# Three layer normalisations of an attention stage moved off VectorE, and a row buffer in DRAM dropped

## The chip, the cores and the metric

The kernel runs on one core of a Trainium2 chip. The metric is the device time of one execution in microseconds (us), the median of several runs.

## What is computed

x has shape (16, 512, 256) in float32. The reference is two sandwiches around a residual:

```
x = x + LN( attn( LN(x) ) )      # attn(h) = h + W_out · softmax(q k / 4) v + b_out,  q, k, v = W_qkv · (LN(h)·gamma + beta) + b_qkv
x = x + LN( moe( LN(x) ) )       # 8 experts of width 512, the best 2 by softmax, silu(gate)·up, down
```

LN is (x - mean) / sqrt(var + 1e-5) over the 256 columns. There are 16 heads of 16 columns. What matters here are the four LN of the attention part, numbered as in the kernel: y = LN(x) is normalisation 1; z = LN(y), the one inside `attn`, follows from the same mean and variance; a = LN(y + attention output + bias) is normalisation 3, and x2 = x + a; xn2 = LN(x2) is normalisation 4, the input of the router and the experts. All are rounded in float32.

## The kernel before, in words

Four stages follow each other: weights are prepared (to about 29 us), `attention` runs over the 16 images (to about 1420 us), `route` and `experts` run the experts over 72 blocks of rows (to about 2100 us), and `finish` adds up. The change touches `attention` and its caller `build` alone.

`attention` takes one image of 512 rows at a time, as [128 partitions, 4, 256]. Its order is written out by hand: each engine has a `body(b)` of 16 steps `s` with four turns `r` each, called for b = -2 to 18, and the parts of several images are interleaved in it. The step of image b computes, per turn, one tile of scores for the row maxima (`sm`, L678, TensorE) that VectorE reduces (`a_mx`, L958), and one tile of transposed scores (`stp`, L686) that ScalarE turns into exponentials (`a_probs`, L778); in turn 1 TensorE multiplies the exponentials of the step before with v (`cacc`, L656). `sm` and `stp` have two banks each, so that TensorE's `sm` of turn r waits for VectorE's maximum of turn r-2, and the same for `stp` and the exponentials. Everything else is an `extra`, hung behind a turn by the tables `USES` (TensorE) and `extras` (ScalarE, VectorE); `BY_TILE` names those of VectorE that come as four instructions in one go, `SPREAD` those that come as one per turn. GpSimd has no turns, it goes through its own list in order, and so does SP's DMA queue. An `extra` of lag -1 works for image b-1, and so on.

The route of the rows through normalisation 1, image i = b+2: GpSimd loads x to `xa` (L518); VectorE takes the statistics in step 7 (L790); GpSimd computes rs = 1/sqrt(var+eps) and r2 (L469 to L471, L540, L542); VectorE writes y = (xa - mean)·rs in step 12 (L798, four instructions); ScalarE writes z = y·r2 in step 14 (L748); GpSimd stores y to DRAM (`y_d`, L567). Three bodies later, for i = b-1, GpSimd first stores the 16-bit rows of another image (L523, behind VectorE's `a_xn_s`, L877), then loads x again to `xp` (L528) and y to `yp` (L532), and adds the bias to `yp` (L534). VectorE adds the attention output (`a_a`, L842) in steps 7 and 8, takes statistics, normalises in step 11 (L798, `lna`, one instruction per turn), GpSimd forms x2 = xp + a (L557), VectorE takes statistics of x2 in step 13 (four L790 in one go) and writes xn2 (L798, `xn2`, four in one go) in step 0 of the next body, for PE to transpose and ScalarE to round.

q and k take a way over DRAM: ScalarE and VectorE split them in high and low parts (`a_qk_hi` L710, `a_qk_lo` L835), SP's queue writes them (L419), reads them back stacked for another layout (`stack`, L430), and between these it carries the row maxima (`max_rows`, L436 and L439: write to `mt_d`, wait, read to `q_st`).

Beside this, VectorE does the router's small steps (`route_step`, L896 to L927), 21 instructions on [128, 32] for image b-3, at fixed turns:

```
for n in range(16):
    route_at[1 + n // 2, 2 * (n % 2)] = (3 + n, -3)
```

So step n = 10 (`a_hot`, L914) comes in step 4, turn 2, n = 14 (`a_pick`, L910) in step 6, turn 2. Both are `tensor_tensor` with both inputs in SBUF.

Of the kernel before, what the change touches and what calls it, by code (L numbers as in the profile page):

```python
# [9 lines left out]
ALU = mybir.AluOpType  # L10
# [3 lines left out]
P = 128  # L14
# [250 lines left out]
BY_TILE = ("stats1", "stats3", "stats4", "y", "lna", "xn2")  # L265
SPREAD = ("stats1", "stats3", "lna")
# [16 lines left out]
def attention(nc, W, x, y_d, x2_d, xn2_d, table_d, qk_d, mt_d, router, w_src, w_max, cleared):  # L283
# [6 lines left out]
    with ExitStack() as ctx:  # L290
# [8 lines left out]
        y = sb("y", [P, 4, 256])  # L299
# [36 lines left out]
        r2 = sb("r2", [P, 4])  # L336
# [9 lines left out]
        x_in, xp_in, yp_in = sem("x_in"), sem("xp_in"), sem("yp_in")  # L346
        y_out, x2_out, xn2_out, entered = sem("y_out"), sem("x2_out"), sem("xn2_out"), sem("entered")
# [16 lines left out]
        y_done, z_done = sem("y_done"), sem("z_done")  # L364
# [40 lines left out]
        with nc.Block() as block:  # L405
# [59 lines left out]
            def _(pool):  # L465
# [46 lines left out]

                def body(b):
                    if there(b, 2) and not (isinstance(b, int) and b == -2):
                        i = b + 2
                        wait(pool, y_done, 4 * i)
                        carry(pool, pool_passed)
                        pool.dma_start(xa[:], rows(x.rearrange("b s h -> (b s) h"), i)).then_inc(x_in, 16)  # L518
                    if there(b, -2):
# [4 lines left out]
                    if there(b, -1):  # L524
                        i = b - 1
                        wait(pool, x2_done, i)
                        carry(pool, pool_passed)
                        pool.dma_start(xp[:], rows(x.rearrange("b s h -> (b s) h"), i)).then_inc(xp_in, 16)  # L528
                        wait(pool, free["out"], 2 * i)
                        wait(pool, y_out, 16 * (i + 1))  # L530
                        carry(pool, pool_passed)
                        pool.dma_start(yp[:], rows(y_d, i)).then_inc(yp_in, 16)  # L532
                        wait(pool, yp_in, 16 * (i + 1))
                        nc.gpsimd.tensor_tensor(yp[:], yp[:], W["bo"][:].unsqueeze(1).to_broadcast([P, 4, 256]), ALU.add).then_inc(yp_done, 1)  # L534
                    if there(b, 2):
# [3 lines left out]
                        rsqrt(1, i, 6, 0, st[1][:, :, 1], rs[1][:])  # L539
                        nc.gpsimd.tensor_tensor(t2[:], rs[1][:], rs[1][:], ALU.mult).then_inc(rstd[1], 1)  # L540
                        wait(pool, rstd[1], 6 * i + 3)
                        nc.gpsimd.tensor_tensor(t2[:], t2[:], st[1][:, :, 1], ALU.mult).then_inc(rstd[1], 1)  # L542
                        wait(pool, rstd[1], 6 * i + 4)
                        wait(pool, z_done, 4 * i)
                        rsqrt(1, i, 6, 4, t2[:], r2[:])
                    if there(b, -1):
# [3 lines left out]
                        rsqrt(3, i, 2, 0, st[3][:, :, 1], rs[3][:])  # L550
                    if there(b, -1):
# [7 lines left out]
                        rsqrt(4, i, 2, 0, st[4][:, :, 1], rs[4][:])  # L559
# [12 lines left out]
                for s in (y_out, x2_out, xn2_out):  # L572
                    pool.wait_ge(s, 16 * B)
# [121 lines left out]
            def _(act):  # L695
                sc = nc.scalar

                def extra(b, kind, i, lag):
# [859 lines left out]
```

## Time and profile before

| | us |
|---|---|
| three runs: median (lowest to highest) | 2199.22 (2194.36 to 2201.82) |
| the profiled execution: its own time | 2194.53 |
| the profiled execution: span of the trace | 2192.6 |
| attention, from the first statistics to its last instruction | about 30 to 1418 |
| one image in the steady part (x2 of one image to x2 of the next) | 75 to 79 |

The span is what the trace shows from the first to the last instruction; the run's own time is 1.9 us more. The profile's times are microseconds, "mean ns" is the length of one instruction as recorded; instructions on one engine overlap by some 0.1 us, so that four L798 of 0.41 us take 1.37 us. A bracket behind an instruction is the idle time of its engine just before it and what ended it. PE is TensorE's matmuls, PEld its weight loads, DVE is VectorE, ACT ScalarE, POOL GpSimd, SPq the DMA issues of SP.

### The profile page before, as it was taken

The numbers are of one execution on the slowest core, as the hardware profiler recorded it, in microseconds if no ns is written. First come the engines' busy times: TensorE is split into PE (matmuls) and PEld (weight loads), VectorE is DVE, ScalarE is ACT, GpSimd is POOL, SyncE is SP. The second block draws the span as 40 slices with busy tenths as digits, with TensorE's granted clock in tenths as the row PEclk, the third lists the DMA queues.
The fourth block names the chain that finished last, engine by engine and source line by source line (L and its number), as shares of the span: only waits on it lengthen the run. The fifth ranks groups of instructions, "written<-read, shape, count | busy, mean of one in ns | idle before, by whom it ended". The sixth has DMA issues, their size and how long they took to land. (4 is left out here: it accounts for less than half of the span.)

```text
span 2192.6 us, 41874 instructions
## 1 busy us (share of the span) xinstructions
PE 1765.3 (81%) x12055; PEld 1117.5 (51%) x12055; DVE 1375.5 (63%) x2854; ACT 1122.0 (51%) x1954; POOL 798.0 (36%) x1108
## 2 busy tenths in 40 slices
PE   2678888998998999898999896009999999999900
PEld 1333344444444444444444444008999999999800
DVE  5577988888788888878888873172333333333366
ACT  1145565656656665665665562054555555555523
POOL 3000121333332342333343144604444444444368
PEclk9588899989889998989998995559999999999955
DMA  5446445454534545444453521075222222222177
GB/s 164 112 123 188 146 119 145 104 151 112 140 98 123 148 100 133 131 110 128 112 153 90 135 63 48 11 230 175 65 64 70 62 67 65 64 69 63 57 249 258
DMA packets 156690, 254.70 MB, mean 116 GB/s; under 512 B 44816, under 2 KB 89744, under 8 KB 156432
## 3 DMA queue, kind: packets, MB, share of 16 engines
q1 hardware_dynamic: 107936, 144.15, 25.3%
q0 software_dynamic: 31600, 87.85, 13.2%
q10 hardware_dynamic: 17024, 20.97, 3.0%
q8 instruction: 81, 1.33, 0.3%
q14 instruction: 49, 0.40, 0.1%
HBM read 147.37 MB, written 105.51 MB: 115 GB/s over the span
## 5 line engine op out<-in xcount | busy, mean ns | idle before, releaser
L778 ACT ACTIVATE a_probs<-stp 128x512 f32<-128x512 f32 x1024 | 573.0, 598 | 509.4 <-PE stp L686 504.2
L958 DVE TENSOR_REDUCE a_mx<-sm 128x1 f32<-128x512 f32 x1024 | 679.7, 682 | 210.6 <-PE sm L678 208.6
L678 PE MATMUL sm<-k_st,q_st 48*128 48x512 f32 x1024 | 476.9, 520 | 110.5 <-DVE a_mx L958 75.6
L686 PE MATMUL stp<-q_st,k_st 50*128 50x512 f32 x1024 | 463.8, 517 | 23.3 <-DMA q_st<-mt_d 20.8
L678 PEld LDWEIGHTS sm<-k_st,q_st 48*128 48x128 f32 x1024 | 190.2, 206 | 479.2 <-DVE a_mx L958 292.1
L1362 DVE SCALAR_TENSOR_TENSOR e_h<-ps_u,u_scale,e_sg 128x512 f32<-128x512 f32 x144 | 108.1, 750 | 330.3 <-PE ps_u L1273 330.3
L656 PE MATMUL cacc<-a_probs,v_aug 128*32 128x512 f32 x2048 | 309.6, 680 | 1.3 <-ACT a_probs L778 1.2
L1235 POOL DMA_INDIRECT pair_d<-e_yw,e_pair x144 | 141.9, 985 | 285.7 <-ACT e_yw L1338 260.3
L686 PEld LDWEIGHTS stp<-q_st,k_st 50*128 50x128 f32 x1024 | 184.3, 203 | 41.7 <-issue 19.0
L1227 POOL DMA_INDIRECT e_xg<-xn_d,e_pair x144 | 139.3, 968 | 96.7 <-DMA e_pair<-table_d 53.1
L469 POOL TENSOR_SCALAR a_rs<-a_st 128x4 f32<-128x4 f32 x48 | 11.0, 229 | 420.2 <-DVE a_st L795 420.2
L1271 PE MATMUL ps_g<-e_x_t,we_hi 128*128 128x256 f16 x576 | 157.6, 274 | 1.2 <-ACT e_x_t L1322 1.2
L1273 PE MATMUL ps_g<-e_x_t,we_lo 128*128 128x256 f16 x576 | 157.6, 274 | 0.0
L1272 PE MATMUL ps_g<-e_x_t,we_hi 128*128 128x256 f16 x576 | 157.6, 274 | 0.0
L1284 PE MATMUL ps_y<-we_hi,e_h_t 128*128 x576 | 157.0, 273 | 0.7 <-DVE e_h_t L1367 0.7
L1271 PE MATMUL ps_u<-e_x_t,we_hi 128*128 128x256 f16 x576 | 157.4, 273 | 0.0
L1272 PE MATMUL ps_u<-e_x_t,we_hi 128*128 128x256 f16 x576 | 157.3, 273 | 0.0
L1273 PE MATMUL ps_u<-e_x_t,we_lo 128*128 128x256 f16 x576 | 157.3, 273 | 0.0
L1285 PE MATMUL ps_y<-we_hi,e_h_t 128*128 x576 | 157.0, 273 | 0.0
L1286 PE MATMUL ps_y<-we_lo,e_h_t 128*128 x576 | 157.0, 273 | 0.0
L510 POOL DMA_INDIRECT table_d<-pay,a_row_i x128 | 126.5, 988 | 47.7 <-issue 34.1
L1367 DVE TENSOR_TENSOR e_h_t<-e_h,e_h_t 128x1024 f16<-128x1024 f32 x72 | 88.2, 1225 | 80.9 <-ACT e_h_t L1332 80.9
(216 smaller groups left out, 3211.5 us busy)
## 6 DMA issues: line engine op xcount, KB each, us to landing
qk_d<-a_qk_hi SPq DMA_DIRECT2D x256, 128.0 KB, 2.4
q_st<-qk_d SPq DMA_DIRECT2D x128, 192.0 KB, 3.4
k_st<-qk_d SPq DMA_DIRECT2D x128, 192.0 KB, 4.2
qk_d<-a_qk_lo SPq DMA_DIRECT2D x128, 128.0 KB, 3.9
f_acc<-pair_d SPq DMA_DIRECT2D x32, 512.0 KB, 6.3
y_d<-a_y POOLq DMA_DIRECT2D x16, 512.0 KB, 4.7
a_xp<-in_L_attn_hidden_states POOLq DMA_DIRECT2D x16, 512.0 KB, 8.0
a_yp<-y_d POOLq DMA_DIRECT2D x16, 512.0 KB, 9.0
```

The costliest lines, as they stand in the source:

```text
L656: last = te.matmul(cacc[32 * h:32 * h + 32, :], v_aug[:, jq, HG * gq + h, :], probs[:, jq % 2, h, :], start=(jq == 0), stop=(jq == 3), ski ...
L678: te.matmul(sm[r % 2][:], q_st[at:at + KR, ga, slot, t * P:(t + 1) * P], k_st[at:at + KR, ga, slot, :], start=True, stop=True).then_inc(sm ...
L686: te.matmul(stp[r % 2][:], k_st[at:at + KM, g, r // 2, j * P:(j + 1) * P], q_st[at:at + KM, g, r // 2, :], start=True, stop=True).then_inc ...
L778: sc.activation(probs[:, j % 2, r, :], stp[r % 2][:], ACT.Exp, scale=HD ** -0.5).then_inc(exp_done, 1)
L958: ve.reduce_max(mx[:, ga % 2, row:row + 1], sm[r % 2][:], AX_X).then_inc(max_done[r % 2], 1)
L1235: pool.indirect_dma_start(pair_d, bass.IndirectOffsetOnAxis(ap=pair[:, k, s, 2:3], axis=0), yw[:, k % 4, s, :], None).then_inc(stored[k % ...
L1271: te.matmul(out, weight("hi", e, at, P), x_hi, start=(c == 0), stop=False)
L1272: te.matmul(out, weight("hi", e, at, P), x_lo, start=False, stop=False)
L1273: last = te.matmul(out, weight("lo", e, at, P), x_hi, start=False, stop=(c == 1))
L1284: te.matmul(out, hh_, weight("hi", e, at, 256), start=(c == 0), stop=False)
L1285: te.matmul(out, hl_, weight("hi", e, at, 256), start=False, stop=False)
L1286: last = te.matmul(out, hh_, weight("lo", e, at, 256), start=False, stop=(c == 3))
```

## The change

Normalisation 1's rows y are no longer made. z comes straight from x on ScalarE (step 13, one instruction per turn) with scale r12 = rs·r2 and bias zb = -mean·r12, both made on GpSimd. `yp` is made by GpSimd from the second copy of x as xp·rs + bo, without the term -mean·rs, which is one number per row and falls out in normalisation 3; rs is kept over three bodies in `kept`. The load of `xp` moves ahead of the store of the 16-bit rows; the store and the load of `y_d` go. `lna` and `xn2` move from VectorE to ScalarE (steps 11 and 0, one instruction per turn) with a bias -mean·rs that GpSimd makes (`shift_of`). Cut to its core:

```diff
-BY_TILE = ("stats1", "stats3", "stats4", "y", "lna", "xn2")
-SPREAD = ("stats1", "stats3", "lna")
+BY_TILE = ("stats1", "stats3", "stats4")
+SPREAD = ("stats1", "stats3")
...
+                def shift_of(k, i):
+                    nc.gpsimd.tensor_tensor(shift[k][:], st[k][:, :, 0], rs[k][:], ALU.mult).then_inc(rstd[k], 1)
+                    wait(pool, rstd[k], 4 * i + 3)
+                    carry(pool, pool_passed)
+                    nc.gpsimd.tensor_scalar(shift[k][:], shift[k][:], -1.0, None, ALU.mult).then_inc(rstd[k], 1)
                 def body(b):                                                        # GpSimd
                     if there(b, 2) and not (isinstance(b, int) and b == -2):
                         i = b + 2
-                        wait(pool, y_done, 4 * i)
+                        wait(pool, z_done, 4 * i)
                         carry(pool, pool_passed)
                         pool.dma_start(xa[:], rows(x.rearrange("b s h -> (b s) h"), i)).then_inc(x_in, 16)
+                    if there(b, -1):
+                        i = b - 1
+                        wait(pool, x2_done, i)
+                        carry(pool, pool_passed)
+                        pool.dma_start(xp[:], rows(x.rearrange("b s h -> (b s) h"), i)).then_inc(xp_in, 16)
                     if there(b, -2):
                         i = b - 2
                         wait(pool, xn_lo, i + 1)
                         carry(pool, pool_passed)
                         pool.dma_start(rows(xn2_d, i), xn_s[:].rearrange("p t a h -> p t (a h)")).then_inc(xn2_out, 16)
                     if there(b, -1):
                         i = b - 1
-                        wait(pool, x2_done, i)
+                        wait(pool, free["out"], 2 * i)
+                        wait(pool, xp_in, 16 * (i + 1))
+                        wait(pool, kept_done, 2 * i + 2)
+                        nc.gpsimd.tensor_tensor(yp[:], xp[:], kept[1][:].unsqueeze(2).to_broadcast([P, 4, 256]), ALU.mult).then_inc(yp_done, 1)
+                        wait(pool, yp_done, 2 * i + 1)
+                        nc.gpsimd.tensor_tensor(yp[:], yp[:], W["bo"][:].unsqueeze(1).to_broadcast([P, 4, 256]), ALU.add).then_inc(yp_done, 1)
+                    if there(b, 0):
+                        wait(pool, yp_done, 2 * b - 1)
+                        wait(pool, kept_done, 2 * b + 1)
                         carry(pool, pool_passed)
-                        pool.dma_start(xp[:], rows(x.rearrange("b s h -> (b s) h"), i)).then_inc(xp_in, 16)
-                        wait(pool, free["out"], 2 * i)
-                        wait(pool, y_out, 16 * (i + 1))
+                        nc.gpsimd.tensor_copy(kept[1][:], kept[0][:]).then_inc(kept_done, 1)
+                    if there(b, 1):
+                        wait(pool, kept_done, 2 * b + 2)
+                        wait(pool, rstd[1], 9 * (b + 2))
                         carry(pool, pool_passed)
-                        pool.dma_start(yp[:], rows(y_d, i)).then_inc(yp_in, 16)
-                        wait(pool, yp_in, 16 * (i + 1))
-                        nc.gpsimd.tensor_tensor(yp[:], yp[:], W["bo"][:].unsqueeze(1).to_broadcast([P, 4, 256]), ALU.add).then_inc(yp_done, 1)
+                        nc.gpsimd.tensor_copy(kept[0][:], rs[1][:]).then_inc(kept_done, 1)
...
                         wait(pool, z_done, 4 * i)
+                        nc.gpsimd.tensor_tensor(r12[:], rs[1][:], r2[:], ALU.mult).then_inc(rstd[1], 1)
+                        wait(pool, rstd[1], 9 * i + 7)
+                        nc.gpsimd.tensor_tensor(zb[:], st[1][:, :, 0], r12[:], ALU.mult).then_inc(rstd[1], 1)
+                        wait(pool, rstd[1], 9 * i + 8)
+                        carry(pool, pool_passed)
+                        nc.gpsimd.tensor_scalar(zb[:], zb[:], -1.0, None, ALU.mult).then_inc(rstd[1], 1)
...
+                        rsqrt(3, i, 4, 0, st[3][:, :, 1], rs[3][:])
+                        shift_of(3, i)
...
+                        rsqrt(4, i, 4, 0, st[4][:, :, 1], rs[4][:])
+                        shift_of(4, i)
...
-                    if there(b, 2):
-                        i = b + 2
-                        wait(pool, y_done, 4 * (i + 1))
-                        carry(pool, pool_passed)
-                        pool.dma_start(rows(y_d, i), y[:]).then_inc(y_out, 16)
...
                     elif kind == "z":                                               # ScalarE
-                        wait(act, y_done, 4 * (d + 1))
-                        wait(act, rstd[1], 6 * (d + 1))
-                        wait(act, full["zt"], 2 * d)
-                        for t in range(4):
-                            sc.activation(z[:, t, :], y[:, t, :], ACT.Copy, scale=r2[:, t:t + 1]).then_inc(z_done, 1)
+                        if t == 0:
+                            wait(act, rstd[1], 9 * (d + 1))
+                            wait(act, full["zt"], 2 * d)
+                        sc.activation(z[:, t, :], xa[:, t, :], ACT.Identity, scale=r12[:, t:t + 1], bias=zb[:, t:t + 1]).then_inc(z_done, 1)
+                    elif kind == "lna":
+                        if t == 0:
+                            wait(act, rstd[3], 4 * (d + 1))
+                        sc.activation(a[:, t, :], a[:, t, :], ACT.Identity, scale=rs[3][:, t:t + 1], bias=shift[3][:, t:t + 1]).then_inc(lna_done, 1)
+                    elif kind == "xn2":
+                        if t == 0:
+                            wait(act, rstd[4], 4 * (d + 1))
+                            wait(act, full["xt"], 2 * d)
+                            wait(act, xn_lo, d)
+                        sc.activation(xn2[:, t, :], x2[:, t, :], ACT.Identity, scale=rs[4][:, t:t + 1], bias=shift[4][:, t:t + 1]).then_inc(xn2_done, 1)
...
-                    0: [("v", 0, 0), ("probs", 0, -3), ("ctx", 3, -1)], 1: [("v", 1, 0), ("zt", 0, 1)],
+                    0: [("v", 0, 0), ("probs", 0, -3), ("ctx", 3, -1), ("xn2", 0, -2)], 1: [("v", 1, 0), ("zt", 0, 1)],
...
-                    6: [("xt", 0, -2)], 8: [("ctx", 1, 0)], 9: [("xt", 1, -2)], 10: [("less", 0, -3)], 11: [("qk", 2, 1)],
-                    12: [("qk", 3, 1), ("ctx", 2, 0)], 13: [("lg", 0, -2)], 14: [("ct", 0, -3), ("z", 0, 2)],
+                    6: [("xt", 0, -2)], 8: [("ctx", 1, 0)], 9: [("xt", 1, -2)], 10: [("less", 0, -3)], 11: [("qk", 2, 1), ("lna", 0, -1)],
+                    12: [("qk", 3, 1), ("ctx", 2, 0)], 13: [("lg", 0, -2), ("z", 0, 2)], 14: [("ct", 0, -3)],
...
-                    0: [("xn2", 0, -2)], 1: [("mt", 1, 0), ("zt", 0, 1)], 2: [("cx", 3, -1), ("zt", 1, 1)],   # VectorE
+                    1: [("mt", 1, 0), ("zt", 0, 1)], 2: [("cx", 3, -1), ("zt", 1, 1)],
...
-                    10: [("cx", 1, 0)], 11: [("qk", 2, 1), ("lna", 0, -1)], 12: [("qk", 3, 1), ("y", 0, 2)],
+                    10: [("cx", 1, 0)], 11: [("qk", 2, 1)], 12: [("qk", 3, 1)],
```

## Rows read from the trace of the kernel before

**Rows 1.** The profile's page: busy time of each engine over the span
```profile
PE 1765.3 (81%) x12055; PEld 1117.5 (51%) x12055; DVE 1375.5 (63%) x2854; ACT 1122.0 (51%) x1954; POOL 798.0 (36%) x1108
```

**Rows 2.** Windows of two images: us; PE, PEld, DVE, ACT, POOL busy; PEclk; DMA share
```profile
325.04:400.52 75.48, 65.07 (x390) 31.46 (x388) 63.91 (x147) 46.25 (x89) 14.79 (x19) 0.95 0.49 127
...
554.20:633.24 79.04, 74.34 (x397) 37.54 (x400) 63.76 (x149) 46.88 (x90) 26.77 (x45) 0.85 0.47 121
```

**Rows 3.** Waits of PE from 325 to 1250 us (12 images): sum, times, longest
```profile
PE sm L678 <- DVE a_mx L958: 50.8, 98, 1.7
PE stp L686 <- DMA q_st<-mt_d: 15.3, 11, 1.7
...
PE sm L678 <- DMA k_st<-qk_d: 1.0, 2, 0.8
```

**Rows 4.** Groups of instructions over the span: count, busy us, mean ns
```profile
L1481 ACT ACTIVATE f_s<-f_s,f_nb,f_rs 128x256 f32<-128x256 f32 x64 | 33.1, 588 | 67.2 <-DVE f_nb L1454 67.2
...
L798 DVE TENSOR_SCALAR a_a<-a_a,a_st,a_rs 128x256 f32<-128x256 f32 x64 | 25.4, 404 | 1.6 <-POOL a_rs L471 1.6
...
L798 DVE TENSOR_SCALAR a_y<-xa,a_st,a_rs 128x256 f32<-128x256 f32 x64 | 22.0, 406 | 1.6 <-POOL a_rs L471 1.6
```

**Rows 5.** Timeline of VectorE in step 12: start, us
```profile
713.36 1.37 DVE L798 TENSOR_SCALAR a_y<-xa,a_st,a_rs 128x256 f32<-128x256 f32 x4
```

**Rows 6.** Timeline of PE in the same stretch
```profile
714.34 0.50 PE L678 MATMUL sm<-k_st,q_st 48*128 48x512 f32 x1
...
715.38 0.50 PE L678 MATMUL sm<-k_st,q_st 48*128 48x512 f32 x1 [0.55 <-DVE a_mx L958]
...
720.43 0.49 PE L678 MATMUL sm<-k_st,q_st 48*128 48x512 f32 x1 [1.42 <-DVE a_mx L958]
```

**Rows 7.** Groups of VectorE, 430 to 1240 us (11 images)
```profile
L910 DVE TENSOR_TENSOR a_pick<-a_pick,first 128x32 f32<-128x32 f32 x22 | 15.6, 710 | 0.0
```

**Rows 8.** Timeline of GpSimd and VectorE around the bias addition, steps 3 to 6
```profile
672.36 0.78 POOL L523 DMA_DIRECT2D xn_d<-a_xn_s  x1 [8.38 <-DVE a_xn_s L877]
...
683.22 2.37 POOL L534 TENSOR_TENSOR a_yp<-a_yp,bo 128x1024 f32<-128x1024 f32 x1 [8.59 <-DMA a_yp<-y_d]
...
692.72 0.20 POOL L540 TENSOR_TENSOR a_t<-a_rs 128x4 f32<-128x4 f32 x1
...
670.38 1.21 DVE L877 SCALAR_TENSOR_TENSOR a_xn_s<-a_xn,a_xn_s 128x1024 f16<-128x1024 f32 x1
...
676.04 0.18 DVE L914 TENSOR_TENSOR a_hot<-a_pick,a_total 128x32 f32<-128x32 f32 x1
...
683.59 2.06 DVE L910 TENSOR_TENSOR a_pick<-a_pick,first 128x32 f32<-128x32 f32 x1
```

**Rows 9.** Timeline of PE in the same stretch, steps 5 to 8
```profile
676.87 0.50 PE L678 MATMUL sm<-k_st,q_st 48*128 48x512 f32 x1 [0.72 <-DVE a_mx L958]
...
686.30 0.49 PE L678 MATMUL sm<-k_st,q_st 48*128 48x512 f32 x1 [1.06 <-DVE a_mx L958]
...
691.92 0.60 PE L686 MATMUL stp<-q_st,k_st 50*128 50x512 f32 x2 [1.35 <-DMA q_st<-mt_d]
```

**Rows 10.** Timeline of SP's queue: last q and k write, the stacks, the maxima
```profile
678.04 1.53 SPq L419 DMA_DIRECT2D qk_d<-a_qk_hi  x2
684.63 0.78 SPq L430 DMA_DIRECT2D q_st<-qk_d  x2
...
686.52 0.32 SPq L436 DMA_DIRECT2D mt_d<-a_mt  x1
689.91 0.53 SPq L439 DMA_DIRECT2D q_st<-mt_d  x2
```

**Rows 11.** DMA issues by kind: KB each, median us to landing
```profile
a_xp<-in_L_attn_hidden_states POOLq DMA_DIRECT2D x16, 512.0 KB, 8.0
```

**Rows 12.** Timelines of ScalarE and VectorE in step 11
```profile
706.90 0.69 ACT L710 ACTIVATE a_qk_hi<-misc,b_col 128x512 fp32r<-128x512 f32 x1
...
707.62 0.75 DVE L835 SCALAR_TENSOR_TENSOR a_qk_lo<-misc,b_col,a_qk_hi 128x512 fp32r<-128x512 f32 x1
```

More of the change, by code:

```diff
@@ L280, with attention @@
 BANK = {(kind, i): n % NB for n, (_, kind, i, _) in enumerate(USES)}
-def attention(nc, W, x, y_d, x2_d, xn2_d, table_d, qk_d, mt_d, router, w_src, w_max, cleared):
+def attention(nc, W, x, x2_d, xn2_d, table_d, qk_d, mt_d, router, w_src, w_max, cleared):
     B = x.shape[0]
@@ L335, in attention @@
         rs = {k: sb(f"rs{k}", [P, 4]) for k in (1, 3, 4)}
-        r2 = sb("r2", [P, 4])
+        r2, r12, zb = sb("r2", [P, 4]), sb("r12", [P, 4]), sb("zb", [P, 4])
+        kept = [sb(f"kept{k}", [P, 4]) for k in range(2)]
+        shift = {k: sb(f"shift{k}", [P, 4]) for k in (3, 4)}
         t2 = sb("t2", [P, 4])
@@ L549, in body @@
                         wait(pool, agg[3], 4 * (i + 1))
-                        rsqrt(3, i, 2, 0, st[3][:, :, 1], rs[3][:])
+                        wait(pool, lna_done, 4 * i)
+                        rsqrt(3, i, 4, 0, st[3][:, :, 1], rs[3][:])
+                        shift_of(3, i)
                     if there(b, -1):
@@ L571, in _ @@
                 iterations(pool, body)
-                for s in (y_out, x2_out, xn2_out):
+                for s in (x2_out, xn2_out):
                     pool.wait_ge(s, 16 * B)
@@ L779, in body @@
                             for n, (kind, i, lag) in enumerate(extras.get(s, [])):
-                                if r == turn_of("act", kind, n):
+                                if kind in ("z", "lna", "xn2"):
+                                    extra(b, kind, i, lag, r)
+                                elif r == turn_of("act", kind, n):
                                     extra(b, kind, i, lag)
@@ L839, in extra @@
                         wait(dve, full["out"], 2 * d + i + 1)
-                        wait(dve, yp_done, d + 1)
+                        wait(dve, yp_done, 2 * d + 2)
                         wait(dve, x2_done, d)
@@ L847, in extra @@
                         stats(3, a, d, t)
-                    elif kind == "lna":
-                        if t == 0:
-                            wait(dve, rstd[3], 2 * (d + 1))
-                        normal(3, a, a, lna_done, t)
                     elif kind == "stats4":
@@ L855, in extra @@
                         stats(4, x2, d, t)
-                    elif kind == "xn2":
-                        if t == 0:
-                            wait(dve, rstd[4], 2 * (d + 1))
-                            wait(dve, full["xt"], 2 * d)
-                            wait(dve, xn_lo, d)
-                        normal(4, xn2, x2, xn2_done, t)
                     elif kind == "stats1":
@@ L866, in extra @@
                             wait(dve, x_in, 16 * d)
-                            wait(dve, rstd[1], 6 * d)
+                            wait(dve, rstd[1], 9 * d)
                         stats(1, xa, d, t)
-                    elif kind == "y":
-                        if t == 0:
-                            wait(dve, rstd[1], 6 * d + 2)
-                            wait(dve, z_done, 4 * d)
-                            wait(dve, y_out, 16 * d)
-                        normal(1, y, xa, y_done, t)
                     elif kind == "xn_lo":
@@ L1496, in dram @@
         return nc.dram_tensor(name, shape, dt).ap()
-    y_d, x2_d = dram("y_d", [T, H]), dram("x2_d", [T, H])
+    x2_d = dram("x2_d", [T, H])
     xn2_d = dram("xn2_d", [T + P, 2 * H], F16)
@@ L1515, in build @@
             prepare_weights(nc, W, x, w_qkv, b_qkv, w_out, b_out, gamma, beta, xn2_d, table_d, cleared)
-            attention(nc, W, x, y_d, x2_d, xn2_d, table_d, qk_d, mt_d, router, w_src, w_max, (cleared, 16 * clears(T)))
+            attention(nc, W, x, x2_d, xn2_d, table_d, qk_d, mt_d, router, w_src, w_max, (cleared, 16 * clears(T)))
         with ExitStack() as ctx:
```

22 lines of the change are left out of this document (9 added, 13 removed).

## The prediction

> **What bounds the kernel now.** The first view is the page. TensorE is busy for 81% of the span, VectorE for 63%, ScalarE for 51% and GpSimd for 36% [rows 1], but these are means over four stages, and the change is in attention alone. So the second view is the windows, one for each image: an image takes 75 to 79 us, of which TensorE is busy for 65 to 74, VectorE for 64, ScalarE for 46 and GpSimd for 15 to 27 [rows 2]. TensorE and VectorE are both nearly full, and neither is enough to fill the time: they hold each other up through the two banks of the score maxima. ScalarE has 30 us to spare per image. The two windows differ by 3.6 us although the work is the same; what differs with them is the granted clock, 0.95 against 0.85 of full speed, that is, more or less time at 1.2 instead of 2.4 GHz.
>
> The third view is what TensorE waits for over 12 images: 50.8 us for VectorE's maxima in 98 pieces, 15.3 us for the maxima's way through DRAM in 11 pieces of up to 1.7 us, and 1.0 us for a stacked k [rows 3]. These 4.2 + 1.3 us per image are what can be won or lost directly. The fourth view is the timelines, which tell which instruction of VectorE stands ahead of each wait. All that follows comes from them.
>
> **The change, part by part.** Counts are of images or bodies; I take 14 where an edit bites while the scores run at full load, 13 for what stands beside the router's steps, as these begin three bodies later.
>
> *y goes.* Four instructions of 0.41 us [rows 4] stand in one go of 1.37 us behind turn 2 of step 12 [rows 5]. The two `sm` behind them start 1.04 us apart, with an idle time of 0.55 us that ended with VectorE [rows 6]; where nothing is in the way two of them can follow in 0.33 us or so (half a 0.50 us matmul's record and a little more, my reading of the timeline). I take 0.6 us, the visible wait, as the gain: 14 x 0.6 = -8. The next wait stays: four statistics in one go, not touched by the change, leave TensorE idle for 1.42 us [rows 6].
>
> *lna and xn2 leave VectorE.* Another 8 instructions of about 0.4 us [rows 4]. No wait of TensorE stands right behind either. xn2's four run while TensorE does the v products; lna's come singly. Against a gain here stands ScalarE: its `a_qk_hi` ended at 707.59, and VectorE's `a_qk_lo` began at 707.62 [rows 12], so VectorE was waiting for it. With one lna instruction of 0.59 us (L1481 [rows 4], which has both a scale and a bias per row) behind each of the two exponentials ahead, `a_qk_hi` comes 0.6 to 1.0 us later and VectorE gives back what it won. I take -0.2 us per image, -3; bounds 0, and all 8 instructions on the path, 8 x 0.4 x 14 = -45.
>
> *ScalarE's load.* 8 more instructions and four longer ones, about 4.7 + 0.3 us on an engine with 30 us to spare [rows 2, 4]. Steps 0 and 11 are the full ones: 2 us more each in steps of 4 to 5 us. I take +0.3 us per image for exponentials that come late, +4; bounds 0 and 1 us per image, +14.
>
> *Transfers.* A store and a load of 512 KB per image go, 16.8 MB in all. That load stood exactly where q and k of the next image are written: the last write was issued at 678.04, and the stack had to wait until 684.63 for it; the maxima's write at 686.52 took until 689.91, and TensorE then waited 1.35 us [rows 9, 10]. With one transfer of 512 KB fewer there and `xp` ahead of that stretch, this chain ends earlier by some 2 us, more than the wait. -15.3 us over the 12 images [rows 3], taken as -15 in all; bounds 0 and the same -15. The price is that `xp` now follows `xa` at once, beside the stack of group 3, whose k TensorE awaited already in two places [rows 3]: +2, bounds 0 and 0.8 us x 14 = +11.
>
> *GpSimd and the way it blocks VectorE.* This is the part that decides. GpSimd's addition of the bias takes 2.37 us from 683.22, to 685.59; VectorE's `a_pick` on 32 columns, begun at 683.59, lasted 2.06 us, to 685.65 [rows 8]. Its like takes 0.18 us (L914 in [rows 8]). The group of 22 such instructions has a mean of 710 ns [rows 7], so 11 images lose 22 x 0.53 = 11.6 us, nearly all in the one of each pair that meets GpSimd. TensorE pays for it: 1.06 us idle at 686.30 [rows 9]. Reductions and the subtraction from PSUM beside the addition keep their length. In the new order GpSimd is earlier, since it no longer waits 8.6 us for `y_d` [rows 8]: this meeting in step 6 ends. I take -0.8 us for each of 12 images, -10; bounds 0 and -14.
>
> But it makes a new one. GpSimd's two passes over `yp`, 2.37 us each (for the product with a stride-0 operand I take the addition's time, its nearest row; bounds 1.2, half, and 4.7, double), begin as soon as the store of the 16-bit rows is issued: 672.36 + 0.78 = 673.15 [rows 8]. xp has landed about then, 8.0 us [rows 11] behind an issue at about 664. So the first pass fills 673.2 to 675.6, the second 675.7 to 678.1. VectorE's `a_hot` stands at 676.04 [rows 8], inside the second. It would last until 678.1, 2.0 us instead of 0.18, and TensorE already waits for the maximum behind it: 0.72 us at 676.87 [rows 9]. So the delay goes to TensorE in full, less a little that is caught up later: 1.8 x 13 = +23. Bounds: 0, if `a_hot` falls ahead of or between the passes, and 2.4 x 13 = +31. The distance from `a_xn_s` to `a_hot`, on VectorE alone, is what fixes this, and both GpSimd and VectorE start from `a_xn_s`. So I expect it in every image.
>
> The Trainium skill has a rule for this, in "SBUF — State Buffer", section "Who interferes with whom": VectorE with two inputs in SBUF and GpSimd reading SBUF exclude each other for a whole instruction, and the second to come waits for the end of the first. By that rule the addition's end at 685.59 and `a_pick`'s at 685.65 must nearly agree, and they do; the sum by the rule is the sum above, and without any such exclusion it would be lower by 23.
>
> *GpSimd's small instructions.* Three more for r12 and zb, four for the shifts, two copies, of 0.2 us each (L540 in [rows 8]). In the steady part they end 5 us or more before anyone asks. At the two ends nothing covers them: z of image 0 comes 0.8 us later, and the last image passes two shifts and two ScalarE passes of 4 x 0.49 where VectorE took 1.37: +1.5. Together +2, bounds 0 and +4. For the last images `yp` is no earlier: two passes follow the load where there was one.
>
> *Clock.* The idle time that goes (0.6, 0.8, 1.3 us per image) and what comes (1.8, in one piece) nearly cancel; I take 0 for what the granted clock does. Its price by [rows 2]: 0.15 x 79.04 against 0.05 x 75.48 is 8.1 us of lost clock, or 16 us at 1.2 GHz, for 3.56 us of time, so 0.22 us for one us at the low level. Some 7 us more or less of that per image is 1.5 us, 13 x 1.5 = 19 either way.
>
> **Sum.** -8 - 3 + 4 - 15 + 2 - 10 + 23 + 2 = -5 against the profiled execution's own 2194.53: 2189.5. That execution lay 4.7 us under the median of three, so the median goes from 2199.2 to about 2194. A large saving on VectorE is mostly eaten by one meeting with GpSimd. A measurement of this kernel can tell about 0.3%, 6.6 us, from no change. This case alone: 2182 to 2206.
>
> **Rivals.**
> *VectorE's relief counts for more* (0.22). VectorE gives up 12 instructions of 0.41 us, 4.9 us by their records, and TensorE's waits for it are 4.2 us per image [rows 3], with more behind matmuls still running. If half of the 4.2 goes beyond y's share and the low clock becomes rarer by a third, that is another 1.5 + 0.5 us per image: 2194 - 26 = 2168. For it: 98 waits, not just three per image. Against: their large pieces stand behind things that stay.
> *The new meeting does not happen* (0.10). If xp lands later than GpSimd's turn, or the product is much shorter or longer, `a_hot` slips between the passes: 2194 - 23 = 2171. Against: a late start puts the next such step, one turn pair on, into the second pass.
> *The meeting also takes the clock* (0.18), the case on the slower side. TensorE idle for 0.72 + 2.0 = 2.7 us in one piece at step 5, where the longest now is 1.7, drops to 1.2 GHz for some 7 us more each time: 2194 + 19 = 2213. It decides from the point where one more such drop per image is seen. By the price of the clock, half of that already gives 2204.
> *ScalarE becomes the bound in steps 0 and 11* (0.08). Three more instructions of 0.59 us ahead of the last exponential of a step hold TensorE's context product; 1 us per image more than I took gives 2208. Against: its 30 us to spare.
> That the change does not do what it says can be left out: all 12 instructions are gone in the diff, and nothing repeats them.
>
> **Numbers.** Forecast 0.42, rivals as above. The edges are 2192.6 and 2205.8. Of the forecast's own cases I put a third under the first and a quarter over the second. Faster by over 0.3%: 0.42 x 0.33 + 0.22 x 0.95 + 0.10 x 0.8 = 0.43. Slower: 0.42 x 0.25 + 0.18 x 0.95 + 0.08 x 0.5 = 0.31. Same: the remaining 0.26. The range takes in the two rivals on either side, with 2168 less some spread and 2213 rounded up: 2162 to 2216.
>
> **What would show it.** VectorE busy per image falls from 64 to about 60, ScalarE's rises from 46 to 51. The group of `a_hot` shows a mean near 1.1 us instead of 0.18 with its first of two at about 2 us, and `a_pick` falls to 0.18. TensorE's wait at step 5 grows to over 2 us, that for `q_st` from `mt_d` falls to nearly none, the one after step 12, turn 2 is gone. If `a_hot` stays at 0.18 us, the step that failed is the meeting. If the waits fall as said and the time does not, it is the clock or ScalarE.

## The result and the profile after

The changed kernel takes 2206.85 us (median of 20 runs, 2193.65 to 2216.88) against 2195.24 for the kernel before (20 runs beside it): ratio 1.005, 95% interval 1.0034 to 1.0067. It is slower by 0.5%, 11 us, inside the range, on the other side of the forecast of 2194. The profiled execution took 2207.95 us, with a span of 2206.4. Engines over the whole span, and the granted clock in 40 slices:

```profile
PE 1764.7 (80%) x12055; PEld 1125.0 (51%) x12055; DVE 1309.8 (59%) x2662; ACT 1180.9 (54%) x2082; POOL 834.5 (38%) x1236
PEclk9688899999889889988989985558999999999955
```

VectorE is busy for 66 us less than in [rows 1], ScalarE for 59 us more, as the diff says. TensorE's busy time is the same: the matmuls are the same, and the granted clock did not rise. One image in the steady part (columns as in [rows 2]):

```profile
709.36:787.85 78.49, 70.72 (x396) 36.00 (x396) 60.04 (x138) 50.31 (x98) 29.06 (x53) 0.89 0.43 109
```

78.5 us, where VectorE is busy for 60 and not 64, ScalarE for 50 and not 46. Its like before took 75 to 79. What TensorE waited for over the same 12 images as in [rows 3] (sum, times, longest):

```profile
PE sm L703 <- DVE a_mx L974: 66.4, 83, 2.1
PE sm L703 <- DMA k_st<-qk_d: 4.8, 4, 1.6
PE stp L711 <- DMA q_st<-mt_d: 0.6, 2, 0.5
```

The wait for the maxima's way through DRAM is gone as forecast (15.3 to 0.6 us), that for VectorE's maxima grew by 15.6 in fewer and longer pieces. VectorE's own waits in this stretch say what is new:

```profile
DVE a_mx L974 <- PE sm L703: 159.9, 155, 3.8
DVE a_qk_lo L867 <- ACT a_qk_hi L735: 29.1, 47, 1.0
DVE a_mx L974 <- issue: 18.8, 9, 2.3
```

The last row has no counterpart before: 9 times, about 2.1 us each, VectorE waited for nothing that the profile shows. The timeline of VectorE and TensorE at one of them:

```profile
727.34 0.68 DVE L974 TENSOR_REDUCE a_mx<-sm 128x1 f32<-128x512 f32 x1
730.02 1.29 DVE L974 TENSOR_REDUCE a_mx<-sm 128x1 f32<-128x512 f32 x2 [2.00 <-issue]
730.77 0.79 PE L703 MATMUL sm<-k_st,q_st 48*128 48x512 f32 x1 [1.20 <-DVE a_mx L974]
736.72 0.69 DVE L974 TENSOR_REDUCE a_mx<-sm 128x1 f32<-128x512 f32 x1 [3.83 <-PE sm L703]
```

Behind the last maximum of step 15 (727.34) comes the jump back to the head of the loop; the first maximum of step 0 starts 2.0 us late, and TensorE is idle for 1.20 us. It happens in bodies 5 to 13, that is, at each of the loop's 9 jumps back. The DMA queues of the changed kernel, 590 to 1120 us (packets, MB, share):

```profile
q1 hardware_dynamic: 21965, 44.44, 35.1%
q0 software_dynamic: 5280, 13.73, 8.8%
q14 instruction: 32, 0.26, 0.2%
```

and of the kernel before, where these are all:

```profile
q1 hardware_dynamic: 21949, 44.39, 34.5%
q0 software_dynamic: 7472, 21.60, 14.1%
```

The queue that carries instructions moved 32 packets, 0.26 MB, in the changed kernel and none in the old one. The second thing is the meeting that was forecast, GpSimd's two passes over `yp` and VectorE's `a_hot` (TensorE's row is the matmul behind):

```profile
751.96 1.91 POOL L542 TENSOR_TENSOR a_yp<-a_xp,a_kept 128x1024 f32<-128x1024 f32 x1
753.95 2.35 POOL L544 TENSOR_TENSOR a_yp<-a_yp,bo 128x1024 f32<-128x1024 f32 x1
754.83 1.52 DVE L930 TENSOR_TENSOR a_hot<-a_pick,a_total 128x32 f32<-128x32 f32 x1
757.00 0.50 PE L703 MATMUL sm<-k_st,q_st 48*128 48x512 f32 x1 [2.05 <-DVE a_mx L974]
```

`a_hot` ends at 756.35, GpSimd's pass at 756.30; TensorE waited 2.05 us where it waited 0.72 [rows 9]. Groups over 11 images (mean ns second to last):

```profile
L776 ACT ACTIVATE a_a<-a_a,a_shift,a_rs 128x256 f32<-128x256 f32 x40 | 24.1, 604 | 0.0
L930 DVE TENSOR_TENSOR a_hot<-a_pick,a_total 128x32 f32<-128x32 f32 x22 | 15.3, 696 | 0.0
L926 DVE TENSOR_TENSOR a_pick<-a_pick,first 128x32 f32<-128x32 f32 x22 | 4.0, 184 | 0.0
```

lna's instruction takes 0.60 us on ScalarE (I took 0.59). `a_hot` rose to 0.70 us on the mean, not 1.1, because it came 0.9 us into the second pass and not 0.3: the first pass was shorter than forecast; `a_pick` fell from 0.71 [rows 7] to 0.18. The product with the repeated operand took 1.91 us (I took 2.37).

### The profile page after: what moved, and what is told of

It reads as the page before. It is cut to its first block and busy times, and to the rows that moved or that the text cites. A ratio compares the mean times of both kernels' runs of the same rounds, so it can differ in the third digit from the quotient of the medians.

```text
span 2206.4 us, 42060 instructions
## 1 busy us (share of the span) xinstructions
PE 1764.7 (80%) x12055; PEld 1125.0 (51%) x12055; DVE 1309.8 (59%) x2662; ACT 1180.9 (54%) x2082; POOL 834.5 (38%) x1236
## 5 line engine op out<-in xcount | busy, mean ns | idle before, releaser
L703 PE MATMUL sm<-k_st,q_st 48*128 48x512 f32 x1024 | 467.7, 513 | 135.1 <-DVE a_mx L974 90.5
```

The source lines that it names most:

```text
L703: te.matmul(sm[r % 2][:], q_st[at:at + KR, ga, slot, t * P:(t + 1) * P], k_st[at:at + KR, ga, slot, :], start=True, stop=True).then_inc(sm ...
```

## The experiments

All ratios are to the kernel before on the same chip, with 95% intervals; one ratio carries some 0.003, a difference of two some 0.005 (11 us). The first run was to tell the jump from the meeting. "Place" is the number of an instruction in VectorE's own program, counted from 0. The loop starts at place 733 in the kernel before, with 309 instructions, and at 683 in the changed one, with 293, since 50 instructions ahead of it and 16 in it went. The starts that the expectations name hold; the ends that they name (and the 334 instructions) are 23 to 25 too high.

**Idle instructions ahead of the loop.**

```diff
+                    for _ in range({-1: 120, 0: 0}.get(b, 0) if isinstance(b, int) else 0):   # VectorE, head of body
+                        dve.wait_ge(W["x_first"], 16)
```

> The changed kernel with 60 more VectorE instructions that do nothing (120 waits that are already satisfied, two to an instruction) put ahead of the loop, in body -1, where VectorE idles for 8.7 us anyway. Nothing else is altered, the loop's own instructions least of all; the loop only begins at place 743 of VectorE's program in place of 683. Theory L (loop jump): in the changed kernel VectorE stands for 2.0 to 2.3 us, 9 times, 18.8 us in all, at the first maximum of each body behind the jump back, waiting for nothing that the profile shows, and TensorE is idle for 1.20 us each time; the kernel before has none of these with 733 as the loop's first place. It is where the loop lies in the program that decides. By it these 9 waits vanish and the time falls by 9 x 1.2 = 11 us and up to 15 with the clock: ratio to the kernel before 0.998 to 1.000. Rival M (the meeting of a_hot with GpSimd's second pass, and ScalarE's later qk_hi, make the loss): the waits may go, but the ratio stays at 1.004 to 1.006. If the waits stay, it is not the place but something in the body.

Measured: 0.990 (0.9867 to 0.9933), 2169.3 us: 33 us less than the changed kernel's ratio of 1.005, by instructions that do nothing. VectorE's waits, 325 to 1250 us, and two of its images:

```profile
DVE a_mx L976 <- PE sm L703: 143.2, 165, 2.3
DVE a_qk_lo L867 <- ACT a_qk_hi L735: 30.3, 48, 1.0
```

```profile
693.40:768.00 74.60, 68.01 (x396) 34.47 (x393) 59.90 (x138) 49.92 (x98) 29.04 (x53) 0.93 0.46 114
768.00:840.30 72.30, 65.36 (x396) 33.63 (x398) 59.88 (x138) 50.09 (x98) 29.09 (x54) 0.98 0.49 118
```

The row of 9 waits is gone, the image takes 72 to 75 us, the clock is at 0.93 and 0.98 instead of 0.89. The direct idle time that went at the jump is 1.2 us per image; the image lost 4.5 us in the mean of five (74.0 against 78.5), 3.5 of them as TensorE's busy time: the same matmuls, at the higher clock. TensorE's row of waits shows little of it:

```profile
PE sm L703 <- DVE a_mx L976: 62.3, 83, 2.4
```

It fell by 4.1 us only, from 66.4. Theory L holds; its price was set far too low.

**The same in the kernel before.**

```diff
+                for _ in range(120): dve.wait_ge(filler_step, 12)                  # preparation
+                    for _ in range({-1: 140, 0: 120}.get(b, 0) if isinstance(b, int) else 0):
+                        dve.wait_ge(W["x_first"], 16)
```

> The kernel before with 190 more VectorE instructions that do nothing (380 satisfied waits, in three places before the loop where VectorE idles for 4 to 9 us), so that its loop of 334 instructions runs from place 923 to 1256 in place of 733 to 1066. Theory L: if the loop then reaches over one more block of the instruction memory than it did, the kernel before gets the same wait of 2.0 to 2.3 us at each of 9 jumps, and is slower by 5 to 15 us: ratio 1.002 to 1.007, less than in the changed kernel where its VectorE has work ahead of TensorE there (four normalisations stand in step 0). Rival M: no such wait, ratio 1.000; a ratio over 1.002 without any such wait would say that the added waits themselves cost time at the start.

Measured: 1.015 (1.0116 to 1.0183), 33 us slower, more than either theory gave. VectorE (start, duration, idle before):

```profile
108.18 1.29 DVE L962 TENSOR_REDUCE a_mx<-sm 128x1 f32<-128x512 f32 x2 [5.26 <-issue]
709.07 0.69 DVE L962 TENSOR_REDUCE a_mx<-sm 128x1 f32<-128x512 f32 x1 [0.37 <-issue]
748.99 1.29 DVE L962 TENSOR_REDUCE a_mx<-sm 128x1 f32<-128x512 f32 x2 [2.04 <-issue]
```

The 2.0 us at the jump are there, 9 times, and a short one of 0.37 us in the middle of a body, 9 times too. Work of VectorE in step 0 did not hide them. The idle instructions cost something by themselves as well: the first maximum comes at 68.5 us and not at 66.2, VectorE stands for 5.26 us ahead of the loop (2.82 before, behind TensorE), and x2 of the first image comes at 252.3 us and not at 246.6. So some 6 of the 33 us arose before the loop. From x2 of the third image to that of the thirteenth, inside the loop, an image took 80.2 us against 77.5, which is the other 27.

**Shifted by 256.**

```diff
+                for _ in range(172): dve.wait_ge(filler_step, 12)
+                    for _ in range({-1: 180, 0: 160}.get(b, 0) if isinstance(b, int) else 0):
+                        dve.wait_ge(W["x_first"], 16)
```

> The changed kernel with 256 idle VectorE instructions (512 satisfied waits) ahead of the loop in place of the 60 that took the wait at the jump away; the loop runs from place 939 to 1255. It is the control for theory L: if the instructions are fetched in blocks of 256, as the Trainium skill says in Runtime: NRT & Kernel Launch, section Instruction fetch mechanics, a shift by one whole block puts the loop back where it was against the blocks. Theory L: the 9 waits of 2.0 to 2.3 us are back, as in the changed kernel, and so is the time: ratio 1.003 to 1.009, with 1 to 3 us for the idle instructions at the start (190 of them moved the first maximum from 67.5 to 68.5 us). Rival: any idle instructions ahead of the loop take the wait away, or the wait depends on how far VectorE is ahead at the jump: no such waits, ratio 0.990 to 0.993.

Measured: 1.0108 (1.0079 to 1.0137), slightly over my bound; x2 of the first image came at 257.4 us in place of 246.3, so the start cost 11 us and not 1 to 3. Without them the ratio is about 1.006, near the 1.005 of the changed kernel. The expectation compared 68.5 us with the changed kernel's first maximum; held against that of the kernel before, 66.2, the 190 idle instructions had moved it by 2.3 us. VectorE's waits:

```profile
DVE a_mx L978 <- issue: 18.9, 9, 2.4
```

They are back. So it is the place, taken by blocks of 256, and not that something idle stands ahead. All 14 kernels of this study fit one picture: loops from 733, 734, 740, 743, 753 and 762 (last instruction at 1035 to 1059) have no such wait (0.4 us once at most), those from 683, 923 and 939 (last at 975, 1231, 1231) have it. With an unseen offset of 49 to 84 instructions the former lie in two blocks of 256, the latter in three. This agrees with the Trainium skill, Runtime: NRT & Kernel Launch, section Instruction fetch mechanics: instructions come in blocks of 256, two of which the engine holds, and a jump to a block that it no longer holds must fetch it again. The packets in the instruction queue are there in the four kernels with the wait (32 to 35 of them from 590 to 1120 us) and in none of the ten others. Between the changed kernel and its first variant above only VectorE's program differs, so they are fetches for VectorE.

**The meeting taken away.**

```diff
                         wait(pool, kept_done, 2 * i + 2)
+                        if there(b, -3):
+                            wait(pool, routed, RS * (b - 3) + 9)
                         nc.gpsimd.tensor_tensor(yp[:], xp[:], kept[1][:]...
```

> The changed kernel, with GpSimd's two passes over yp held back until VectorE's a_hot and the a_prob behind it (step 5, turn 0) are done; the next VectorE instructions with two inputs in SBUF come 5.4 us later, and the two passes take 4.3 us. One wait more on GpSimd, nothing taken away. The maximum behind a_hot then comes 1.0 us earlier in each of 11 images in the loop and 13 in all (a_hot's first of two lasted 1.2 us on the mean longer than its like). Theory L: 13 x 0.6 to 1.0, that is 8 to 13 us less than the changed kernel, while the 9 waits at the loop's jump stay; ratio 0.999 to 1.001. Rival M, in which this meeting made the loss of 11 us and more, since TensorE's idle time of 2.05 us there also takes the clock: 15 to 25 us less, ratio 0.993 to 0.998. Third case: TensorE catches the delay up within the image, ratio stays at 1.004.

Measured: 0.9926 (0.9899 to 0.9954): 27 us less. `a_hot` lasts 0.17 to 0.18 us in all 22 cases, the 9 waits stay. One image:

```profile
772.20:847.30 75.10, 68.18 (x396) 35.28 (x398) 58.95 (x138) 50.33 (x98) 29.08 (x54) 0.93 0.45 114
```

It takes 75.1 us at a clock of 0.93, against 78.5 at 0.89 with the meeting. 27 us is slightly more than the rival named, so the meeting is dearer than theory L gave, and theory M is half right: there are two causes.

**Both.** The two edits together.

> Both at once: the changed kernel with the passes over yp held back and 60 idle VectorE instructions ahead of the loop. Theory L: the two gains add, -11 to -15 and -8 to -13 against the changed kernel, ratio to the kernel before 0.992 to 0.996. If the two delays hide one another (TensorE's slack is spent once per image), the sum is less than the two alone, 0.995 to 0.998. Rival M: same as with the passes held back alone.

Measured: 0.9757 (0.9723 to 0.979), 2140.7 us, 2.4% faster than before. The gains add (0.015 + 0.0124 = 0.027 against 0.029), and more than either theory gave. One image:

```profile
762.00:833.00 71.00, 65.42 (x396) 33.18 (x392) 58.77 (x138) 50.00 (x98) 29.03 (x53) 0.98 0.48 120
```

71.0 us at a clock of 0.98, with the same matmuls as the 78.5 us at 0.89.

**The old meeting taken away from the kernel before.**

```diff
                         wait(pool, yp_in, 16 * (i + 1))
+                        if there(b, -3):
+                            wait(pool, routed, RS * (b - 3) + 12)
                         nc.gpsimd.tensor_tensor(yp[:], yp[:], W["bo"]...
```

> The kernel before, with GpSimd's bias addition held back until VectorE's second a_pick on step 6 is done, so that the meeting of the old order (a_pick 2.06 us in place of 0.18, 11.6 us of VectorE over 11 images) goes as well. The place of VectorE's loop is not altered. The prediction priced this meeting at 10 us: ratio 0.995. Theory P (a wait of TensorE costs more than itself, since the clock falls behind it): in the changed kernel 11.4 us of VectorE's time in the same kind of meeting were worth 27 us of the whole; here 20 to 27 us, ratio 0.988 to 0.991. If it stays at 1.000, TensorE's idle time of 1.06 us behind it was made up later.

Measured: 0.9986 (0.9964 to 1.0009): nothing that can be told, though all `a_pick` last 0.18 us. TensorE's waits, to be held against [rows 3]:

```profile
PE sm L680 <- DVE a_mx L960: 45.0, 94, 1.4
PE stp L688 <- DMA q_st<-mt_d: 18.9, 12, 1.8
PE sm L680 <- DMA k_st<-qk_d: 9.4, 14, 1.2
```

VectorE's part fell by 5.8 us, the two DMA rows rose from 16.3 to 28.3. The chain of transfers stood right behind the meeting; by these rows it took the gain, which the next run puts to the test.

**xp ahead of the 16-bit rows, in the kernel before.** This, with the edit above: the load of `xp` moved up behind that of `xa`.

> The kernel before with its bias addition held back, as in the run that took the old meeting away (ratio 0.9986), and now also with the load of xp moved ahead of the store of the 16-bit rows, right behind xa's, where the change has it. It asks what that order is worth by itself; the loads and stores of y stay. In the run without it TensorE waited 18.9 us for the maxima by DRAM and 9.4 us for a stacked k over images 325 to 1250. Theory X (the order of the queue): xp no longer lies in the stretch where q and k are written; these 28 us fall under 12, the ratio to 0.986 to 0.991, and it is here that the meeting's time, taken away without gain, had gone. Rival (number of transfers): the ratio stays within 0.003 of 0.9986. My prediction put both together at 15 us.

Measured: 0.988 (0.9847 to 0.9913), 23 us less than without the move.

```profile
PE sm L682 <- DVE a_mx L962: 50.1, 100, 1.5
PE sm L682 <- DMA k_st<-qk_d: 8.2, 6, 2.3
PE stp L690 <- DMA q_st<-mt_d: 1.8, 2, 1.3
```

The DMA waits fell from 28.3 to 10.0 us. Theory X holds: the order of the queue alone, with y's transfers still there. No run has the new order with the old meeting left in, so what is measured is the pair, 26 us; the split into 3 and 23 holds for taking the meeting away first.

**The transfers added.** A store and a load of 512 KB per image in y's old places on GpSimd's queue, of data that nobody uses.

```diff
                         wait(pool, free["out"], 2 * i)
+                        wait(pool, y_out, 16 * (i + 1))
+                        wait(pool, y_in, 16 * i)
+                        pool.dma_start(y[:], rows(y_d, i)).then_inc(y_in, 16)
...
+                    if there(b, 2):
+                        wait(pool, rstd[1], 9 * (b + 3))
+                        pool.dma_start(rows(y_d, b + 2), y_src[:]).then_inc(y_out, 16)
```

> The changed kernel without meeting and without the wait at the jump, with one store and one load of 512 KB per image added, in the places on GpSimd's queue where y's stood (the store at the end of the body, the load behind that of the 16-bit rows); they move data nobody uses. xp stays ahead of the 16-bit rows. Prediction: a load there is worth most of 15 us, by TensorE's wait for the maxima's way through DRAM (1.3 us per image): ratio 0.979 to 0.983, with that wait back at 8 us or more over images 325 to 1250. Rival: it was the order of the queue, xp behind the rows, not the number of transfers, that made this wait: ratio within 0.002 of 0.9757. With the clock's price the first case can reach 0.986.

Measured: 0.9808 (0.9774 to 0.9842), against 0.9757. The difference is as large as its uncertainty, and the wait for the maxima's way came to 6.2 us, not 8 (3.8 without the transfers), while that for k fell from 6.4 to 1.4. Inconclusive: 0 to 22 us. In the traces ten images of the loop took 71.8 us each against 71.5, while x2 of the first image came 7 us later (253.4 against 246.2), so the loop shows next to no price for the number of transfers.

**Four instructions where y's stood.**

```diff
+                    elif kind == "burst":
+                        ve.tensor_scalar(y[:, t, :], W["wq_lo"][:, 0, 0:256].bitcast(F32), W["b_col"][:, 0:1], W["b_col"][:, 1:2],
+                                         ALU.subtract, ALU.mult).then_inc(burst_done, 1)
-                    12: [("qk", 3, 1)],
+                    12: [("qk", 3, 1), ("burst", 0, 2)],
```

> The changed kernel without meeting and without the wait at the jump, with four VectorE instructions of y's kind and size (scale and shift of 128x256, on data nobody uses) where y's four stood, behind turn 2 of step 12. Loop at place 762 to 1082. The prediction priced them at 0.6 us per image, 8 us: ratio 0.9795. Theory P, by the price that the jump's wait showed (2.1 us of VectorE cost 33 to 37 us in 9 or 10 images, 1.7 us per us): 1.4 us x 1.7 x 14 = 33 us, ratio 0.990. Between them: 0.983 to 0.987.

Measured: 0.986 (0.9818 to 0.9902): 23 us, three times my term, two thirds of theory P's. Five images took 74.1 us each at a clock of 0.94, against 71.8 at 0.96; over ten images it was 74.8 at 0.92 against 71.5 at 0.97.

**lna and xn2 back on VectorE.** ScalarE's two kinds of extras out, `normal()` and VectorE's two in their old steps.

> The changed kernel without meeting and without the wait at the jump, but with lna and xn2 back on VectorE in their old places (ScalarE does z alone; GpSimd still computes the two shifts, which nobody reads). Loop at place 734 to 1059. It prices the move of these 8 instructions per image. The prediction put it at 3 us less 4 us for ScalarE: by it the ratio stays within 0.001 of 0.9757. Theory P: VectorE's 3.2 us per image count in part, for 0.5 to 1.5 us of the time of an image: 7 to 20 us slower, ratio 0.979 to 0.985. Should ScalarE's later exponentials cost more than VectorE wins, it becomes faster: 0.970 to 0.974.

Measured: 0.9724 (0.969 to 0.9759), 2138.5 us: not slower, and not told apart from 0.9757. Five images late in the loop take some 71.7 us each either way. Over ten it is 72.5 us with both back on VectorE against 71.5, all by two early images of 76.6 and 75.5 us in this one trace. So what VectorE's 3.2 us per image are worth in the loop lies between nothing and 1 us, and is not shown closer. At the end there is a price for having lna on ScalarE. GpSimd in body 15, the last with scores (the inverse deviations, then the sum that waits for lna), with lna on ScalarE:

```profile
1253.56 0.24 POOL L470 TENSOR_SCALAR a_rs<-a_st 128x4 f32<-128x4 f32 x1 [11.25 <-DVE a_st L833]
1262.58 2.36 POOL L588 TENSOR_TENSOR a_x<-a_xp,a_a 128x1024 f32<-128x1024 f32 x1 [6.94 <-ACT a_a L778]
```

and on VectorE:

```profile
1249.34 0.24 POOL L470 TENSOR_SCALAR a_rs<-a_st 128x4 f32<-128x4 f32 x1 [11.26 <-DVE a_st L833]
1252.92 2.36 POOL L588 TENSOR_TENSOR a_x<-a_xp,a_a 128x1024 f32<-128x1024 f32 x1 [1.50 <-DVE a_a L836]
```

9.0 us from one to the other against 3.6, as each of ScalarE's four stands in its turn between exponentials. The whole distance from x2 of the last but two images to x2 of the last but one is 69.6 us against 58.6.

**lna alone back on VectorE.**

> The changed kernel without meeting and without the wait at the jump, with lna alone back on VectorE; xn2 stays on ScalarE. Both back gave 0.9724, none back 0.9757. In both back, x2 of the last but one image came 58.6 us behind the one before, in none back 69.6 us, since lna's four instructions stand between exponentials on ScalarE. If it is lna at the end that costs, this one keeps that gain, and xn2's absence adds what VectorE wins in the steady images (0.5 us each): 0.970 to 0.973. If xn2 on ScalarE is the costly one, 0.975 or more.

Measured: 0.9741 (0.9705 to 0.9776). x2 of the last but one image comes 57.5 us behind the one before (69.6 with lna on ScalarE, 66.8 in the changed kernel, 57.9 before). In all 14 kernels it is 64.3 to 69.6 with lna on ScalarE and 57.5 to 62.0 with it on VectorE, so it is lna that costs there; xn2 on ScalarE gave nothing that can be told.

**Everything back but the order of xp.**

> The changed kernel without meeting and without the wait at the jump, with lna and xn2 back on VectorE, the four instructions of y's kind behind step 12, turn 2, and the two transfers of 512 KB, all at once: in load it is the kernel before with its meeting taken away (0.9986), but with xp ahead of the 16-bit rows and the product on GpSimd. If the pieces add as they were measured one by one (burst 0.0103, transfers 0.0051), 0.9724 + 0.0154 = 0.988, and the rest of the way to 0.9986, 0.011, is the order of xp. If burst and transfers cost more together than alone, up to 0.9986, and the order is worth nothing.

Measured: 0.9871 (0.9834 to 0.9908). The sum of the single ones was 0.988, and the run with only xp moved in the kernel before gave 0.988. The account closes within the 0.005 that a difference carries.

## Why the prediction missed

The term that failed is one that the sum did not have: the list of what the change does named instructions removed from VectorE, and not that the loop behind them lies elsewhere in its program. That made a wait of 2.1 us at each of 9 jumps, worth 33 us (0.015 removed from the changed kernel, 0.017 from the one without meeting; put into the kernel before it cost 27 us beside the idle instructions' own). Without it the changed kernel is at 0.990, some 2173 us by the median of before, on the side that the forecast leaned to. But that is 22 us of gain where the forecast had 5: several of the other terms were off too, and it is luck that they nearly cancelled the jump.

The other terms, by 2195 us for one of ratio:
- y's four instructions: forecast -8, measured -23, with four instructions of the same size put back. The place was right, the size too small: I counted the idle time seen and not the clock that comes back with it.
- lna and xn2 off VectorE: -3 and +4 for ScalarE. The whole is +7 with an uncertainty of 11. A loss is seen at the end, 11 us of one image (69.6 against 58.6) of which 5 lie in one chain (9.0 against 3.6), and not where I put it, behind late exponentials in each image; a gain of up to 1 us per image in the loop stays open.
- The transfers: -15 and +2. The wait went, as said, but two terms were hidden in it: the order of xp is worth 23 us, their number 0 to 22.
- The old meeting gone: -10. Measured 3 us, not told from 0: the chain of transfers was late next. I had read both waits in the same stretch [rows 9] and summed them. With the order of xp the two gave 26 us, where the sum had 23 for both together, so their sum was about right and the split was not.
- The new meeting: +23. Measured 27 and 31 (from 1.005 to 0.9926, from 0.990 to 0.9757). Place and partner were as forecast; that the size came near was luck. I took 1.8 us per image and one us of time for each. `a_hot`'s first of two was only 1.0 us longer on the mean, TensorE's wait was 2.05 us and not 2.7, and each us of `a_hot` cost more than two, with the clock.
- The prediction puts the sum 23 us lower if VectorE and GpSimd did not exclude each other. Both meetings would be missing then, so it is 23 less 10, that is 13 us.
- Clock: 0. Wrong as a separate term. The waits at the jump and at the new meeting came with time at the lower level, so that 2.1 us of VectorE at the jump cost 4.5 us of an image.
- Rivals: that the meeting also takes the clock was in part right. The granted clock of five images rose with the meeting away, from 0.89 to 0.93 (and from 0.94 to 0.96 where the jump's wait was gone too), and an image lost 3.3 us (2.2). The price was 27 to 31 us, not the 42 of that rival, and the meeting alone does not make the kernel slower: with it and without the jump's wait it is at 0.990. That VectorE's relief counts for more comes near the 2173 us without the jump's wait, but a large part of these is the order of xp.

Sum of what was measured: -23 + 7 - 34 (with 11 for the transfers) - 3 + 29 + 33 = +9, against +11 seen. They agree more closely than the uncertainty of some 11 us in each difference allows one to expect. The offset of 49 to 84 instructions is inferred, no trace shows it.

The best version is the changed kernel with 30 idle instructions ahead of VectorE's loop (it starts at 734) and the two passes held back until `a_prob`, with lna and xn2 back on VectorE: 0.9724, 2138.5 us. Those with lna alone back (0.9741) or neither (0.9757) can't be told from it.

## What to carry to other kernels

Count where a hardware loop lies before and after an edit: instructions removed or added ahead of it put a fetch of some 2 us into every turn here, or took one out, and the profile shows it as a wait for "issue" and as packets in the instruction queue. Where the borders of the blocks lie the count alone does not tell, so shift the loop by some idle instructions and measure. Two waits that stand one behind the other in the same stretch are not summed: take one away on the chip, and see whether the other grows. A row of VectorE's time is no price by itself: by the rows 18.8 us at the jump cost 33 to 37 us, 11.4 us at the new meeting 27 to 31, some 19 us of y's kind (14 x 1.37) 23, and 11.6 us at the old meeting next to nothing, as another wait stood behind it.

## What the runs showed that was not expected

- The jump's wait: 2.0 to 2.3 us of VectorE, 9 times, 18.8 us by the row; 33 to 37 us of the kernel's time.
- A second wait of 0.37 us in mid body where the loop lies in three blocks, seen in the kernel before with 190 idle instructions, but not in the changed one.
- Idle instructions that VectorE passes where it would wait anyway: 60 cost nothing that can be seen. 190 moved the first maximum by 2.3 us and x2 of the first image by 5.7, 256 by 3.8 and 11.1. There VectorE stood once, at 108 and 111 us, for 5.26 and 7.60 us, waiting for "issue".
- GpSimd's product of 128x1024 with a repeated operand took 1.89 to 1.91 us, the addition 2.35.
